# Attention scores as four products in array tiles of 64 rows and 64 columns, in a layer on eight cores

## The chip, the cores and the metric

One Trainium2 chip (trn2), all 8 cores, each running the same program on its own two sequences of the batch of 16. The metric is device time in microseconds (us) of the slowest core. TensorE, VectorE, ScalarE, GpSimd and SyncE are the engines; in rows of the profile they are PE (matmuls), PEld (its weight loads), DVE, ACT, POOL and SP.

## The reference

One transformer layer with 16 sequences of 2048 tokens and width 1024:

```python
x = x + attn(layernorm(x))     # 16 heads of 64, causal softmax, Wo, then a second layernorm inside
x = x + ffn(layernorm(x))      # hidden 3072, integer weights / 127, silu(gate) * up, down

scores = einsum('bhse,bhte->bhst', q, k)
scores = where(causal, scores / sqrt(64), -inf)
attn   = softmax(scores)
out    = einsum('bhst,bhte->bhse', attn, v)
y = x + heads @ Wo;  y = layernorm(y) * gamma + beta
```

## The kernel before, in words

A core has 4096 tokens in 8 chunks of 512; chunk g belongs to sequence g // 4. The attention part runs over the chunks, the feed-forward part follows and runs over the same chunks again with the weights held in the on-chip memory.

Attention goes in **steps**. A step is one pair of heads `pr` (8 pairs; the two heads of a pair lie in partitions 0 to 63 and 64 to 127 of `qb` and `kb`), one chunk of 512 queries, and one tile `tau` of 128 keys. There are 640 steps; where the key tile lies on the diagonal only 384, 256 or 128 of the 512 query columns are left (`width`). In a step

- `scores` (L470 to L484) makes, for each of the two heads, the product of 128 keys (stationary) and up to 512 queries (moving) over the 64 rows of the head. Its two products lie in two row tiles of TensorE, 64 rows by 128 columns each, and write the two banks of `spair[step % 2]`. Only the last one raises the semaphore `sc`;
- ScalarE takes both banks in one exponential, into `pb` (L863), and raises `ex`; on the diagonal VectorE multiplies with the mask (L741);
- `values` (L486 to L511) makes two products with the values (L504, into `p4`) and two with ones, for the sums (L509, into `p5`). They lie in two column tiles, 128 rows by 64 columns.

Two steps form a **block** on TensorE: two calls of `scores`, then a portion of filling, then the `values` of the two steps before. So scores wait for the exponential of two steps ago (L477), since there are two pairs of banks. The portions of filling are written out by a planner (`FILL`, `portions`): projections of q, k, v and Wo (`project`, L404, two column tiles of 128 by 64), the spreading of the reciprocal sums (L446), norms of q and k (L452, four column tiles of 128 by 32), a bound (L457) and transposes of the normed input (L464, 128 by 128). The order on each engine is fixed by the program; TensorE, VectorE, ScalarE and GpSimd run through the same list of portions.

The feed-forward part (L536, L542, L557) uses the full array, 128 by 128.

Of the kernel before, what the change touches and what calls it, by code (L numbers as in the profile page):

```python
# [79 lines left out]
def width(g, tau):  # L80

    j = tau - 4 * (g % 4)
    return (512, 0) if j <= 0 else (512 - 128 * j, 128 * j)


def first_step(g):
    return sum(8 * ntiles(c) for c in range(g))
# [95 lines left out]
def kent(seq, c, p):  # L183

    if seq == 0:
        return c * 8 + p
    return ((0, 1, 8, 9, 16, 17, 24, 25), (2, 3, 4, 5, 6, 7, 10, 11),
            (12, 13, 14, 15, 18, 19, 20, 21), (22, 23, 26, 27, 28, 29, 30, 31))[c][p]
# [24 lines left out]
def build_program():  # L213
# [18 lines left out]
    def at(name, shape, dtype, offset):  # L232
        return nc.alloc_sbuf_tensor_at(name, shape, dtype, offset=base + offset)
# [6 lines left out]
    kb = at("kb", [128, 32, 512], BF16, 65536)  # L240
    vb = at("vb", [128, 32, 512], BF16, 98304)
    zt = at("zt", [128, 8, 512], BF16, 131072)
    qb = at("qb", [128, QRING, 512], BF16, 139264)
# [63 lines left out]
    def qent(g, p):  # L307
        return (8 * g + p) % QRING
# [26 lines left out]
    with ExitStack() as stack:  # L335
# [7 lines left out]
        spair = [s01, s23]  # L343
# [38 lines left out]
        def _(pe):  # L382
# [11 lines left out]
            def all_emptied(f):  # L394

                pe.wait_ge(S.fed, EMPTIED[f][0])
                if EMPTIED[f][1]:
                    pe.wait_ge(S.fea, EMPTIED[f][1])
# [70 lines left out]
            def scores(step):  # L469
                g, pr, tau = TILE_OF[step]  # L470
                w, off = width(g, tau)
                if step == first_step(g):
                    all_emptied(GROUP_NO[g - 1, "v", 3])
                elif (pr, tau) == (4, 0):
                    all_emptied(GROUP_NO[g, "s", 1])
                if step >= 2:
                    pe.wait_ge(S.ex, step - 1)  # L477
                ke, qe, c = kent(g // 4, tau // 4, pr), qent(g, pr), 128 * (tau % 4)
                for h in range(2):
                    r = slice(64 * h, 64 * h + 64)  # L480
                    last = pe.matmul(spair[step % 2][:, h, 0:w], kb[r, ke, c:c + 128],  # L481
                                     qb[r, qe, off:off + w], start=True, stop=True,
                                     tile_position=(64 * h, 0), skip_group_check=True)
                last.then_inc(S.sc, 1)  # L484

            def values(t):  # L486
# [29 lines left out]
            for g in range(NCH):  # L516
                for m, portion in enumerate(PORTIONS[g]):
                    step = first_step(g) + 2 * m
                    scores(step)
                    scores(step + 1)  # L520
                    for kind, i, lo, hi in portion:
                        fill(g, kind, i, lo, hi)
                    if step >= 2:
                        values(step - 2)
                        values(step - 1)
            for t in range(NSTEP - 2, NSTEP):
                values(t)
            for c in range(NCH):
                pe.wait_ge(S.tev, 4 * (c + 1))
                for hc in range(NHC):  # L530
# [4 lines left out]
                    for dc in range(8):  # L535
                        last = pe.matmul(gbank[hc % 2], wg[hc][:, 128 * dc:128 * dc + 128],  # L536
                                         z2t[c % 2][:, dc, :], start=(dc == 0), stop=(dc == 7))
# [3 lines left out]
                    for dc in range(8):  # L541
                        last = pe.matmul(ubank[hc % 2], wu[hc][:, 128 * dc:128 * dc + 128],  # L542
                                         z2t[c % 2][:, dc, :], start=(dc == 0), stop=(dc == 7))
# [4 lines left out]
                for j in range(8):  # L548
# [3 lines left out]
                    for hc in range(NHC):  # L552
                        if j == 0:
                            pe.wait_ge(S.hm, NHC * c + hc + 1)
                            if c == 0 and hc % 8 == 0:
                                pe.wait_ge(d_wd[hc // 8], 128)
                        last = pe.matmul(dbank[j % 2][:], hb[hc][:, 128 * t:128 * t + 128],  # L557
                                         wd[hc][:, 512 * half:512 * half + 512], start=(hc == 0),
                                         stop=(hc == NHC - 1))
# [565 lines left out]
```

## Time and profile before

| | |
|---|---|
| median of 3 runs, us | 2105.16 (2104.72 to 2109.67) |
| the profiled execution: span of its slowest core, us | 2104.4 (cores from 2098.4 to 2104.4) |
| mean granted TensorE clock of the cores | 0.991 to 0.993 of full speed |
| instructions of the slowest core | 36671, of which 13088 matmuls and as many weight loads |
| attention part, first and last scores | 64.6 us and 1084.2 us from the start of the span |

The profile is of one execution. Its own time is listed by the span of its slowest core, 2104.4 us; the median of the timed runs is 0.8 us above that. Busy time of TensorE counts matmuls that overlap only once, and the end of a matmul in the record is modelled; starts are what can be compared. "Idle before, releaser" names what ended the idle time ahead of an instruction.

### The profile page before, as it was taken

The numbers are of one execution on the slowest core, as the hardware profiler recorded it, in microseconds if no ns is written. First come the engines' busy times: TensorE is split into PE (matmuls) and PEld (weight loads), VectorE is DVE, ScalarE is ACT, GpSimd is POOL, SyncE is SP. The second block draws the span as 40 slices with busy tenths as digits, with TensorE's granted clock in tenths as the row PEclk, the third lists the DMA queues.
The fourth block names the chain that finished last, engine by engine and source line by source line (L and its number), as shares of the span: only waits on it lengthen the run. The fifth ranks groups of instructions, "written<-read, shape, count | busy, mean of one in ns | idle before, by whom it ended". The sixth has DMA issues, their size and how long they took to land.

```text
span 2104.4 us, 36671 instructions; the slowest of 8 cores (2098.4 to 2104.4 us)
## 1 busy us (share of the span) xinstructions
PE 1966.2 (93%) x13088; PEld 892.9 (42%) x13088; DVE 812.7 (39%) x1360; ACT 838.0 (40%) x1177; POOL 283.9 (13%) x270
## 2 busy tenths in 40 slices
PE   4899999998988989999889999999999999999999
PEld 2444444443444444443334444444444444444444
DVE  3345637436557573642556312112121211212211
ACT  1466676776735667678763211010110101011010
POOL 5121213103123121331322000000000000000000
PEclk9999999999999999999999999999999999999999
DMA  9610302101103030143973520201102020110201
GB/s 191 118 31 22 111 21 71 62 12 61 64 28 118 24 111 11 46 111 56 151 160 80 121 71 6 95 1 65 36 24 77 6 95 1 55 46 6 85 1 50
DMA packets 61948, 131.76 MB, mean 63 GB/s; under 512 B 6864, under 2 KB 23504, under 8 KB 61776
## 3 DMA queue, kind: packets, MB, share of 16 engines
q1 hardware_dynamic: 46512, 101.80, 14.9%
q0 software_dynamic: 15264, 27.62, 8.3%
q8 instruction: 113, 1.85, 0.4%
q14 instruction: 59, 0.48, 0.1%
HBM read 115.07 MB, written 41.94 MB: 75 GB/s over the span
## 4 chain that ended last, share of the span: by engine, by line
PE 82%; issue 5%; ACT 5%; DVE 4%; DMA 2%; POOL 1%; ACTq 0%; DVEq 0%; SPq 0%; POOLq 0%
PE p L404 18%; PE s L536 16%; PE p L557 16%; PE s L542 16%; PE s L481 6%; PE p L504 5%; PE p L509 4%; ACT pb L863 4%; DMA wv_s<-wv 1%; DVE small L568 1%; PE p L464 1%; DVE pb L741 1%; DVE yb L635 1%; DVE yb L666 1%; PE p L446 0%
## 5 line engine op out<-in xcount | busy, mean ns | idle before, releaser
L863 ACT ACTIVATE pb<-s,small 128x1024 bf16<-128x1024 f32 (+3 forms) x640 | 593.8, 984 | 232.2 <-PE s L481 231.3
L875 ACT ACTIVATE sg<-s 128x512 f32<-128x512 f32 x192 | 114.6, 597 | 833.3 <-PE s L536 833.2
L536 PE MATMUL s<-z2t,fw 128*128 128x512 bf16 x1536 | 362.9, 379 | 0.0
L542 PE MATMUL s<-z2t,fw 128*128 128x512 bf16 x1536 | 362.8, 379 | 0.0
L557 PE MATMUL p<-fw,hb 128*128 128x512 bf16 x1536 | 332.8, 379 | 0.0
L767 DVE TENSOR_TENSOR hb<-sg,s 128x512 bf16<-128x512 f32 x192 | 132.0, 688 | 495.7 <-PE s L542 476.7
L504 PE MATMUL p<-pb,vb 128*64 128x512 bf16 (+3 forms) x1280 | 226.3, 352 | 29.8 <-DVE pb L741 17.2
L481 PE MATMUL s<-qb,kb 64*128 64x512 bf16 (+3 forms) x1280 | 191.8, 352 | 41.8 <-ACT pb L863 36.7
L557 PEld LDWEIGHTS p<-fw,hb 128*128 128x128 bf16 x1536 | 150.3, 98 | 181.2
L542 PEld LDWEIGHTS s<-z2t,fw 128*128 128x128 bf16 x1536 | 150.3, 98 | 181.2
L536 PEld LDWEIGHTS s<-z2t,fw 128*128 128x128 bf16 x1536 | 149.7, 98 | 181.9 <-issue 2.5
L509 PE MATMUL p<-pb,cb_s 128*64 128x512 bf16 (+3 forms) x1280 | 221.2, 349 | 0.0
L781 DVE SCALAR_TENSOR_TENSOR xr<-p,xr 128x512 f32<-128x512 f32 x64 | 44.3, 691 | 271.2 <-PE p L557 271.2
L404 PE MATMUL p<-wv_s,zt 128*64 128x512 bf16 x1024 | 131.3, 391 | 18.4 <-ACT vb L823 8.3
L404 PE MATMUL p<-zt,wk_s 128*64 128x512 bf16 x1024 | 131.9, 392 | 9.8 <-DVE yb L635 3.6
L404 PE MATMUL p<-wo_s,an 128*64 128x512 bf16 x1024 | 130.3, 387 | 4.4 <-ACT qb L823 2.3
L404 PE MATMUL p<-zt,wq_s 128*64 128x512 bf16 x1024 | 126.9, 386 | 2.1 <-DVE yb L635 1.1
L481 PEld LDWEIGHTS s<-qb,kb 64*128 64x128 bf16 x1280 | 52.1, 93 | 174.7 <-issue 168.0
L922 POOL TENSOR_TENSOR xr<-xr,bet 128x1024 f32<-128x1024 f32 x32 | 75.2, 2351 | 353.2 <-DVE yb L635 353.2
L504 PEld LDWEIGHTS p<-pb,vb 128*64 128x64 bf16 x1280 | 76.6, 110 | 100.2 <-issue 52.6
L916 POOL TENSOR_TENSOR sqb<-qb 128x512 bf16<-128x512 bf16 x64 | 81.4, 1280 | 237.9 <-ACT qb L823 131.1
L916 POOL TENSOR_TENSOR sqb<-kb 128x512 bf16<-128x512 bf16 x64 | 70.3, 1100 | 216.7 <-DVE kb L612 95.6
(61 smaller groups left out, 1267.6 us busy)
## 6 DMA issues: line engine op xcount, KB each, us to landing
xr<-x SPq DMA_DIRECT2D x67, 512.0 KB, 3.9
x<-xr SPq DMA_DIRECT2D x32, 512.0 KB, 2.8
o<-xr SPq DMA_DIRECT2D x32, 512.0 KB, 2.7
xin<-x SPq DMA_DIRECT2D x29, 512.0 KB, 3.7
z<-z2b SPq DMA_DIRECT2D x32, 256.0 KB, 2.2
zi<-z SPq DMA_DIRECT2D x128, 64.0 KB, 3.2
fw<-wg POOLq DMA_DIRECT2D x24, 256.0 KB, 15.0
fw<-wu POOLq DMA_DIRECT2D x24, 256.0 KB, 17.4
```

The lines of the kernel that those rows point to most:

```text
L404: last = pe.matmul(bank[r, :], w_of(dc)[:, r], rhs_of(dc), start=(dc == 0), stop=(dc == 7), tile_position=(0, 64 * h), skip_group_check=True)
L481: last = pe.matmul(spair[step % 2][:, h, 0:w], kb[r, ke, c:c + 128], qb[r, qe, off:off + w], start=True, stop=True, tile_position=(64 * h, ...
L504: pe.matmul(p4[r, off:off + w], vb[:, ve, hc:hc + 64], pb[t % NPB][:, h, 0:w], start=(tau == 0), stop=end, tile_position=(0, 64 * h), skip ...
L509: last = pe.matmul(p5[r, off:off + w], onesw(pr), pb[t % NPB][:, h, 0:w], start=(pr == 0 and tau == 0), stop=(pr == 7 and end), tile_posit ...
L536: last = pe.matmul(gbank[hc % 2], wg[hc][:, 128 * dc:128 * dc + 128], z2t[c % 2][:, dc, :], start=(dc == 0), stop=(dc == 7))
L542: last = pe.matmul(ubank[hc % 2], wu[hc][:, 128 * dc:128 * dc + 128], z2t[c % 2][:, dc, :], start=(dc == 0), stop=(dc == 7))
L557: last = pe.matmul(dbank[j % 2][:], hb[hc][:, 128 * t:128 * t + 128], wd[hc][:, 512 * half:512 * half + 512], start=(hc == 0), stop=(hc == ...
L767: v.tensor_tensor(hb[hc][:], sg[hc % 2][:], ubank[hc % 2], ALU.mult).then_inc(S.hm, 1)
L863: a.activation(pb[step % NPB][:, :, 0:w], spair[step % 2][:, :, 0:w], ACT.Exp, bias=bias[g % 2][:, pr:pr + 1], scale=0.125).then_inc(S.ex, 1)
L875: a.activation(sg[hc % 2][:], gbank[hc % 2], ACT.Silu, scale=1.0 / 127.0).then_inc(S.silu, 1)
L916: g_.tensor_tensor(sqb[:, i % 4, :], src, src, ALU.mult).then_inc(S.sq, 1)
L922: g_.tensor_tensor(xr[t % 3][:], xr[t % 3][:], bet[:], ALU.add).then_inc(S.xb, 1)
```

## The change

In `scores`, each of the two products of 64 rows and 128 columns becomes two products of 64 rows and 64 columns. The 128 keys are split in two halves of 64, and each half is written to its own 64 partitions of the same bank. The semaphore rises on the last of the four.

```diff
                 for h in range(2):
                     r = slice(64 * h, 64 * h + 64)
-                    last = pe.matmul(spair[step % 2][:, h, 0:w], kb[r, ke, c:c + 128],
-                                     qb[r, qe, off:off + w], start=True, stop=True,
-                                     tile_position=(64 * h, 0), skip_group_check=True)
+                    for j in range(2):
+                        o = slice(64 * j, 64 * j + 64)
+                        last = pe.matmul(spair[step % 2][o, h, 0:w], kb[r, ke, c + 64 * j:c + 64 * j + 64],
+                                         qb[r, qe, off:off + w], start=True, stop=True,
+                                         tile_position=(64 * h, 64 * j), skip_group_check=True)
                 last.then_inc(S.sc, 1)
```

## Rows read from the trace of the kernel before

**Rows 1.** The page: busy time, and the chain that ended last.

```profile
PE 1966.2 (93%) x13088; PEld 892.9 (42%) x13088; DVE 812.7 (39%) x1360; ACT 838.0 (40%) x1177; POOL 283.9 (13%) x270
...
PE 82%; issue 5%; ACT 5%; DVE 4%; DMA 2%; POOL 1%; ACTq 0%; DVEq 0%; SPq 0%; POOLq 0%
PE p L404 18%; PE s L536 16%; PE p L557 16%; PE s L542 16%; PE s L481 6%; PE p L504 5%; PE p L509 4%; ACT pb L863 4%; DMA wv_s<-wv 1%; DVE small L568 1%; PE p L464 1%; DVE pb L741 1%; DVE yb L635 1%; DVE yb L666 1%; PE p L446 0%
```

**Rows 2.** Busy time by stretches: one of attention, one of feed-forward.

```profile
core 7: us, PE busy (x) PEld busy (x) DVE busy (x) ACT busy (x) POOL busy (x), PEclk, DMA share, GB/s
...
300.00:500.00 200.00, 185.90 (x1638) 82.11 (x1636) 105.22 (x185) 147.80 (x181) 41.58 (x25) 1.00 0.12 41
...
1300.00:1500.00 200.00, 200.00 (x929) 90.67 (x927) 43.36 (x59) 20.30 (x34) 0.00 (x0) 1.00 0.16 53
```

**Rows 3.** Timeline of TensorE's matmuls, 701.0 to 703.3 us: start, length of the run.

```profile
701.19 0.40 PE L452 MATMUL p<-sqb,cb_s 128*32 128x512 bf16 x4
701.52 0.41 PE L504 MATMUL p<-pb,vb 128*64 128x512 bf16 x2
701.76 0.38 PE L509 MATMUL p<-pb,cb_s 128*64 128x512 bf16 x2
701.98 0.38 PE L504 MATMUL p<-pb,vb 128*64 128x512 bf16 x2
702.19 0.38 PE L509 MATMUL p<-pb,cb_s 128*64 128x512 bf16 x2
702.51 0.55 PE L481 MATMUL s<-qb,kb 64*128 64x512 bf16 x4
702.99 0.62 PE L404 MATMUL p<-wv_s,zt 128*64 128x512 bf16 x4
```

**Rows 4.** The same timeline from 702.98 us, with the second step by itself.

```profile
702.73 0.33 PE L481 MATMUL s<-qb,kb 64*128 64x384 bf16 x2
```

**Rows 5.** Who waited for whom: us in total, times, longest us.

```profile
ACT pb L863 <- PE s L481: 231.3, 219, 4.6
...
PE s L481 <- ACT pb L863: 36.7, 76, 2.2
```

**Rows 6.** Timelines of TensorE and ScalarE, 930 to 936 us.

```profile
931.72 0.39 PE L481 MATMUL s<-qb,kb 64*128 64x512 bf16 x2
932.72 0.39 PE L481 MATMUL s<-qb,kb 64*128 64x512 bf16 x2 [0.61 <-ACT pb L863]
...
934.89 0.61 PE L481 MATMUL s<-qb,kb 64*128 64x512 bf16 x4
935.43 0.84 PE L404 MATMUL p<-zt,wq_s 128*64 128x512 bf16 x6
...
930.46 4.12 ACT L863 ACTIVATE pb<-s,small 128x1024 bf16<-128x1024 f32 x4
935.44 1.11 ACT L863 ACTIVATE pb<-s,small 128x1024 bf16<-128x1024 f32 x1 [0.85 <-PE s L481]
```

**Rows 7.** Timeline of all engines, 700 to 712 us: two rows of weight loads.

```profile
701.19 0.10 PEld L452 LDWEIGHTS p<-sqb,cb_s 128*32 128x32 bf16 x4 [0.41 <-issue]
...
702.50 0.11 PEld L481 LDWEIGHTS s<-qb,kb 64*128 64x128 bf16 x4 [0.41 <-issue]
```

**Rows 8.** Groups of weight loads by line: busy us, mean ns.

```profile
L504 PEld LDWEIGHTS p<-pb,vb 128*64 128x64 bf16 x1280 | 76.6, 110 | 100.2 <-issue 52.6
...
L481 PEld LDWEIGHTS s<-qb,kb 64*128 64x128 bf16 x1280 | 52.1, 93 | 174.7 <-issue 168.0
...
L452 PEld LDWEIGHTS p<-sqb,cb_s 128*32 128x32 bf16 x128 | 3.4, 93 | 14.9 <-issue 14.8
```

**Rows 9.** Timeline of TensorE's matmuls, 316.2 to 316.8 us.

```profile
316.14 0.61 PE L481 MATMUL s<-qb,kb 64*128 64x512 bf16 x4
316.68 0.34 PE L464 MATMUL p<-cb_s,zb 128*128 128x128 bf16 x3
```

**Rows 10.** Timeline of TensorE's weight loads, 702.4 to 703.3 us.

```profile
702.99 0.36 PEld L404 LDWEIGHTS p<-wv_s,zt 128*64 128x64 bf16 x6 [0.37 <-issue]
```

**Rows 11.** Groups of matmuls by line and shape: the scores.

```profile
L481 PE MATMUL s<-qb,kb 64*128 64x512 bf16 x896 | 153.5, 385 | 29.0 <-ACT pb L863 24.5 <-ACT vb L823 2.0 <-DVE vb L615 0.4
...
L481 PE MATMUL s<-qb,kb 64*128 64x384 bf16 x128 | 21.1, 323 | 4.7 <-ACT pb L863 4.5
...
L481 PE MATMUL s<-qb,kb 64*128 64x256 bf16 x128 | 18.3, 282 | 2.3 <-ACT pb L863 2.2
...
L481 PE MATMUL s<-qb,kb 64*128 64x128 bf16 x128 | 14.4, 219 | 5.9 <-ACT pb L863 5.5
```

## Prediction

> **What bounds the kernel now.** I read the page first, then the stretches, then the order of TensorE's work around one block of scores, then who waits for whom.
>
> The page says that the matmul row of TensorE is busy 93% of the span and that the chain of work that ended last runs through TensorE for 82%, through ScalarE for 5% and through "issue" for 5%. The scores (L481) have 6% of that chain and the exponentials that read them (L863) 4% [rows 1]. Two stretches tell how full TensorE really is [rows 2]: in the feed-forward part 929 products of 512 columns pass in 200 us, 0.215 us each, with no hole. In the attention part there are holes, and some are at the scores.
>
> The timeline of TensorE shows them [rows 3]. A row there is a run of like products, with its first start; between starts I subtract. Two products in the two column tiles of the value step (L504, L509) start together and the next pair follows 0.21 to 0.22 us later, so two tiles run side by side in the time of one product. The scores do the same with two row tiles. But wherever the shape of the tiles changes, 0.1 us goes missing: from the last pair of L509 at 702.19 to the first scores at 702.51 are 0.32 us, of which 0.215 are columns. On the way out, the second step's pair, 384 columns wide, starts at 702.73 [rows 4] and L404 at 702.99: 0.26 us, of which 384 columns are 0.16 (three quarters of 0.215). So a block of scores (two steps, then the filling, then the values) pays about 0.1 us at each side, and all 320 blocks do.
>
> ScalarE is the other limit, and only in places. It waited 219 times, 231 us in all, for scores; the scores waited 76 times, 37 us, for an exponential [rows 5]. In a stretch where they do, a second pair of scores starts 1.00 us after the first, right when ScalarE goes on without a pause [rows 6]: there a few hundredths more on TensorE cost nothing.
>
> **The change.** Each of the 640 steps issues four products of 64 rows and 64 columns in place of two of 64 rows and 128 columns, so 1280 more matmuls and 1280 more weight loads. Nothing moves between engines or queues, no wait is added, the semaphore still rises once a step, on the last product. Columns streamed by a tile, bytes, the exponentials and the masks stay.
>
> Term 1, the columns themselves: **0**, if the four tiles run side by side. The nearest row with four tiles is the norm product L452, 128 rows by 32 columns: its four products take 0.40 us as recorded, first start to last end, where a pair of L509 takes 0.38 and a pair of scores 0.39, and its four loads take 0.10 us together at 93 ns each [rows 3, 6 to 8]. So four pairs of load and product are issued within about 0.01 us; issuing eight instructions more in a block is no bound.
>
> Term 2, the weight loads. A load of the scores, 128 columns wide, is recorded at 93 ns, one of 64 columns in the value step at 110 ns, although it is half as wide [rows 8]. The loads of a later product lie beside the running one, so what counts is the second set after a change of tile shape. With 64-column loads it starts 0.24 us after the first (L504 at 701.52, L509 at 701.76), with the scores' loads 0.22 us (702.51 and 702.73) [rows 3, 4]. I take +0.02 us a block: the new loads are 64 columns wide, so the value step is the nearest. By the Trainium skill (TensorEngine Tiling, Restrictions and Gotchas) column tiling rules out the fast weight load. The trace agrees, 110 ns against 93 for half the columns; by this the change gives up the quick loads that the scores have today, and it speaks against it.
>
> Term 3, the change of shape at either side. It does not go away: the trace has a case where only the rows change, from the scores to the transposes L464 (64 by 128 to 128 by 128), and there a block takes 0.54 us from its first start to what follows (316.14 to 316.68), just as a block that goes on with L404 (934.89 to 935.43) [rows 6, 9]. Only the columns change between L452 and L504, and this takes 0.33 us from first start to first start, 0.12 over the columns, where a pair of scores leaves 0.10 to 0.11 [rows 3, 4]. So after four tiles the way out is 0.00 to 0.02 us longer; I take +0.01.
>
> Sum for a block on the path: +0.03 us, bounds 0.00 (loads and way out as now) and 0.06 (0.02 for the second set, 0.02 for the way out, and 0.02 more if the third and fourth load of the second set come as late again).
>
> How many blocks are on the path: the scores' 6% of 2104.4 us are 126 us, and a block holds 0.54 us, so 234 blocks; from the other side, L863's 4% are 84 us of the path, two exponentials of 1.11 us for a block [rows 6], so 38 blocks are ScalarE's and 282 remain. I take 250. The cover of the others is the 37 us of waits for exponentials [rows 5], 0.48 us each, so it lasts. The dearer scores also come to ScalarE later, but its 231 us of waits are the same path seen from the other side and are not added.
>
> 250 x 0.03 = **+7.5 us**. The profiled execution spans 2104.4 us, the median of the runs is 2105.2, so 0.8 lie around the span or between runs: 2104.4 + 7.5 + 0.8 = 2112.7, and I say 2112.5. The bounds give 2105 to 2120. A measurement of this kernel can tell about 0.3%, 6.3 us, from no change, so the likeliest case lies on that line.
>
> **The rivals.**
>
> *Hidden or free (same):* the four tiles cost what two do, 0.00 to 0.01 us a block, at most 250 x 0.01 = 2.5 us, 2105 to 2108. For it: four loads are issued in the time of one [rows 7]. Against: the 0.24 us after each change into 64-column tiles [rows 3].
>
> *The second set's loads aren't hidden (slower):* no row has two sets of four tiles in succession; in the value step a load passes one waiting product, here the last would have to pass three. If they wait for the running products, the second set comes 0.1 us late, the length of one load [rows 8], about what a change of shape costs [rows 3]: 250 x 0.10 = 25 us, 2130. The Trainium skill (TensorE: Matmul & The Clock Gate, Part 3) says that a weight load overlaps a running product only when it is for other rows, and the new tiles share their rows in twos. Against it: in L404 two column tiles share all rows, and the loads of the next pair still begin while the first pair runs, six within 0.36 us [rows 10].
>
> *Two rounds (slower):* the pairs of column tiles over 64 rows run after each other. Then the scores' columns are streamed twice: 448 steps of 512 columns at 0.215 us, and 64 each at 384, 256 and 128 columns [rows 11], 96 + 21 = 117 us, of which 250 of 320 blocks on the path, 91 us: 2197. Against it: four tiles in L452, two and two in every other form.
>
> *The switch gets cheaper (faster):* this is the one on the other side. The new tiles have the 64 columns of those in the steps ahead of and behind them; if the change at either side of a block took less than its 0.1 us, the block would gain instead of lose. It decides from 0.04 us saved a block, since 0.03 are lost; if both sides went wholly, 0.2 us less 0.03 over 250 blocks are 42 us, 2063, and half of that is 2087. The same end comes in part from shorter tiles that drain sooner. Against it: changing rows alone costs 0.1 us at L464 [rows 9], changing columns alone 0.12 after L452 [rows 3].
>
> **How the numbers follow.** The forecast, 0.01 to 0.06 us a block, 0.70, cut in the middle by the line of 0.3% and so 0.35 same and 0.35 slower; hidden or free 0.10, same; loads not hidden 0.11, slower; two rounds 0.04, slower; cheaper switch 0.05, faster. Together faster 0.05, same 0.45, slower 0.50. The range takes the forecast with its bounds and half of the dearer loads, 2104.5 to 2127; outside stay the two rounds, the cheaper switch and the upper half of the loads, some 0.15.
>
> **What the profile of the changed kernel would show.** L481 with 2560 products and 2560 loads, 64 by 64, loads near 110 ns. In a block of 512 columns twice, what follows the scores starts 0.57 us after their first start, not 0.54 (0.54 to 0.55: hidden; 0.64: loads not hidden; 0.97: two rounds; under 0.5: cheaper switch), with the way in still 0.31 to 0.32. ScalarE's waits for L481 rise by some 7 us, the feed-forward part keeps its 0.215 us a product. I am wrong if the span moves by more than 15 us, or if it moves while the block stays at 0.54, which would put the cause outside the scores.

## The result and the profile after

The changed kernel took 2112.9 us (median of seven executions) against 2105.7 for the kernel before, +7.2 us, ratio 1.003 with a 95% interval of 1.0019 to 1.0041. In some executions the cores of one die show a lower granted clock and the time is longer; with these left out, as in every difference below, the median of the changed kernel is 2111.5 us and the rise 5.8 us, while the ratios are recorded by means, which stand above the medians where one mild case stayed in (e5_twice_first, e6_twice_second, e10_eight_again). A second set gave 2113.9 against 2105.7, +8.1 us, 1.0038 (1.0025 to 1.0052). The forecast was 2112.5, +7.5 on its own terms; measured is a rise of 6 to 8 us.

The page of the changed kernel: busy time, the chain that ended last, and the groups of the scores and of the exponentials.

```profile
span 2111.4 us, 39231 instructions; the slowest of 8 cores (2105.1 to 2111.4 us)
...
PE 1975.4 (94%) x14368; PEld 903.5 (43%) x14368; DVE 815.0 (39%) x1360; ACT 838.3 (40%) x1177; POOL 283.9 (13%) x270
...
PE 82%; issue 5%; ACT 5%; DVE 4%; DMA 2%; POOL 1%; ACTq 0%; DVEq 0%; SPq 0%; POOLq 0%
...
L865 ACT ACTIVATE pb<-s,small 128x1024 bf16<-128x1024 f32 (+3 forms) x640 | 594.1, 984 | 238.8 <-PE s L483 237.6
...
L483 PE MATMUL s<-qb,kb 64*64 64x512 bf16 (+3 forms) x2560 | 201.0, 362 | 41.0 <-ACT pb L865 35.8
...
L483 PEld LDWEIGHTS s<-qb,kb 64*64 64x64 bf16 x2560 | 62.5, 104 | 174.7 <-issue 168.1
```

There are 2560 products and 2560 loads of 64 by 64, a load recorded at 104 ns where the 128 columns took 93 [rows 8]. The exponentials' own time is what it was, the shares of the chain have not moved, but ScalarE's waits for scores went from 231.3 us [rows 5] to 237.6, +6.3 us, where the span of the slowest core rose by 7.0: this one number holds nearly the whole change. The feed-forward part is as before:

```profile
1300.00:1500.00 200.00, 200.00 (x928) 90.62 (x927) 43.41 (x59) 20.30 (x34) 0.00 (x0) 1.00 0.16 53
```

One block of scores, the same as that of [rows 3] (a step of 512 columns, one of 384, then L404), in the timeline of TensorE of the changed kernel:

```profile
707.75 0.38 PE L511 MATMUL p<-pb,cb_s 128*64 128x512 bf16 x2
708.06 0.57 PE L483 MATMUL s<-qb,kb 64*64 64x512 bf16 x8
708.57 1.92 PE L404 MATMUL p<-wv_s,zt 128*64 128x512 bf16 x16
```

The same timeline from 708.55 us, which splits off the second step, then ScalarE's in the changed kernel and in the kernel before:

```profile
708.30 0.33 PE L483 MATMUL s<-qb,kb 64*64 64x384 bf16 x4
```

```profile
708.64 1.11 ACT L865 ACTIVATE pb<-s,small 128x1024 bf16<-128x1024 f32 x1 [0.86 <-PE s L483]
```

```profile
703.05 1.11 ACT L863 ACTIVATE pb<-s,small 128x1024 bf16<-128x1024 f32 x1 [0.83 <-PE s L481]
```

The way in is 0.31 us (0.32 before), the second set starts 0.24 us after the first (0.22 before), L404 follows 0.27 us after that (0.26), so the block takes 0.51 us where it took 0.48. A block of two full steps takes 0.56 us (0.54 in [rows 6]):

```profile
701.57 0.63 PE L483 MATMUL s<-qb,kb 64*64 64x512 bf16 x8
702.13 0.62 PE L404 MATMUL p<-zt,wk_s 128*64 128x512 bf16 x4
```

The rows round to 10 ns. From the starts themselves, over all 320 blocks of a core and with the columns taken off, the median extra is: second set 12 ns late before and 26 now; last product of a set 4 ns behind the first before and 10 now; way in 98 and 95; from the block's first start to what follows, over the columns, 109 and 129. So a block costs TensorE 20 ns more. ScalarE sees more than that: where it waited for a block's first scores (219 times), its exponential started a median of 547 ns after the first product before and 577 now, 30 ns later.

The weight loads of the same block, all eight of them, in the timeline of the changed kernel:

```profile
708.06 0.14 PEld L483 LDWEIGHTS s<-qb,kb 64*64 64x64 bf16 x8 [0.41 <-issue]
```

They are over by 708.20, also those of the second set, which starts at 708.30. So the second set does not wait for its own loads. The first set is recorded as starting 2 ns after its loads start, though a load is recorded at 104 ns: its loads are the ones with nothing to hide behind, and what they take shows up as the distance to the second set. The two runs that bear on this are e1_half and e4_mixed below.

### The profile page after: what moved, and what is told of

The parts are those of the page before. It is cut to its first block, busy times and chain, and to the rows that moved or that the text cites. A ratio compares the mean times of both kernels' runs of the same rounds, so it can differ in the third digit from the quotient of the medians.

```text
span 2111.4 us, 39231 instructions; the slowest of 8 cores (2105.1 to 2111.4 us)
## 1 busy us (share of the span) xinstructions
PE 1975.4 (94%) x14368; PEld 903.5 (43%) x14368; DVE 815.0 (39%) x1360; ACT 838.3 (40%) x1177; POOL 283.9 (13%) x270
## 4 chain that ended last, share of the span: by engine, by line
PE 82%; issue 5%; ACT 5%; DVE 4%; DMA 2%; POOL 1%; ACTq 0%; DVEq 0%; SPq 0%; POOLq 0%
PE p L404 18%; PE s L538 16%; PE p L559 16%; PE s L544 16%; PE s L483 6%; PE p L506 5%; PE p L511 4%; ACT pb L865 4%; DMA wv_s<-wv 1%; DVE small L570 1%; DVE pb L743 1%; PE p L464 1%; DVE yb L637 1%; PE p L446 0%; DVE yb L668 0%
## 5 line engine op out<-in xcount | busy, mean ns | idle before, releaser
L865 ACT ACTIVATE pb<-s,small 128x1024 bf16<-128x1024 f32 (+3 forms) x640 | 594.1, 984 | 238.8 <-PE s L483 237.6
L483 PE MATMUL s<-qb,kb 64*64 64x512 bf16 (+3 forms) x2560 | 201.0, 362 | 41.0 <-ACT pb L865 35.8
L404 PE MATMUL p<-wv_s,zt 128*64 128x512 bf16 x1024 | 131.0, 390 | 17.6 <-ACT vb L825 8.4
L404 PE MATMUL p<-zt,wk_s 128*64 128x512 bf16 x1024 | 132.1, 393 | 9.2 <-DVE yb L637 3.6
L483 PEld LDWEIGHTS s<-qb,kb 64*64 64x64 bf16 x2560 | 62.5, 104 | 174.7 <-issue 168.1
L404 PE MATMUL p<-wo_s,an 128*64 128x512 bf16 x1024 | 129.7, 386 | 4.4 <-ACT qb L825 2.2
L404 PE MATMUL p<-zt,wq_s 128*64 128x512 bf16 x1024 | 126.7, 386 | 2.1 <-DVE yb L637 1.1
```

Source lines behind the costliest of these rows:

```text
L404: last = pe.matmul(bank[r, :], w_of(dc)[:, r], rhs_of(dc), start=(dc == 0), stop=(dc == 7), tile_position=(0, 64 * h), skip_group_check=True)
L483: last = pe.matmul(spair[step % 2][o, h, 0:w], kb[r, ke, c + 64 * j:c + 64 * j + 64], qb[r, qe, off:off + w], start=True, stop=True, tile_ ...
L865: a.activation(pb[step % NPB][:, :, 0:w], spair[step % 2][:, :, 0:w], ACT.Exp, bias=bias[g % 2][:, pr:pr + 1], scale=0.125).then_inc(S.ex, 1)
```

## The experiments

Times are differences of medians against the kernel before, run beside each. Starts quoted to the nanosecond are medians over a core's blocks, as above. The last column gives the slowest core of the profiled execution and in brackets the range over its eight cores.

| run | products a step | us, and ratio (95%) | second set late, ns | last after first product, ns | first product to exponential, ns | ScalarE's wait for scores, us |
|---|---|---|---|---|---|---|
| before | 2, 64 by 128 | 0 | 12 | 4 | 547 | 231.3 (231.0 to 231.9) |
| the change | 4, 64 by 64 | +5.8, 1.003 (1.0019 to 1.0041) | 26 | 10 | 577 | 237.6 (235.8 to 237.9) |
| e1_half | 2, 64 by 64 | +4.8, 1.0023 (1.0014 to 1.0032) | 26 | 3 | 561 | 235.1 (232.3 to 235.2) |
| e2_eight | 8, 64 by 32 | +9.7, 1.0045 (1.0032 to 1.0058) | 12 | 23 | 597 | 239.7 (239.7 to 241.5) |
| e8_two32 | 2, 64 by 32 | -0.5, 1.0001 (0.9992 to 1.001) | 12 | 3 | 547 | 231.0 (230.9 to 231.8) |
| e3_order | 4, other order | +7.7, 1.0035 (1.0022 to 1.0048) | 26 | 10 | 577 | 239.1 (235.6 to 239.2) |
| e9_change_again | 4, 64 by 64 | +8.1, 1.0038 (1.0025 to 1.0052) | 26 | 10 | 577 | 237.4 (236.8 to 238.7) |
| e10_eight_again | 8, 64 by 32 | +9.5, 1.006 (1.0037 to 1.0083) | 12 | 23 | 597 | 240.7 (240.0 to 241.1) |

**Half the products: is it the width of a load or the number of instructions?** The scores of the upper 64 keys are left out.

```diff
-                    for j in range(2):
+                    for j in range(2 if step < first_step(1) + 2 else 1):
```

> Two products of 64 rows by 64 columns a step, for the lower 64 keys alone; the scores of the upper 64 keys of each tile are left out (from the second chunk on, the exponential reads old values there). As many products and loads as before, but the loads are 64 columns wide. Theory (the width of the load sets the delay of the second set): the second step's pair starts 0.24 us after the first as in the changed kernel, not 0.227, the last product of a set starts 4 ns after the first, a block of two full steps takes 0.55 to 0.56 us against 0.54 before and 0.56 changed, time +3 to +5 us, ratio 1.002. Rival (the number of instructions sets it): block and time as before, 0.54 us and 1.000.

Timeline of TensorE in this run, from two windows, and ScalarE's:

```profile
706.26 0.56 PE L483 MATMUL s<-qb,kb 64*64 64x512 bf16 x4
706.75 1.92 PE L404 MATMUL p<-wv_s,zt 128*64 128x512 bf16 x16
```

```profile
706.50 0.33 PE L483 MATMUL s<-qb,kb 64*64 64x384 bf16 x2
```

```profile
706.82 1.11 ACT L865 ACTIVATE pb<-s,small 128x1024 bf16<-128x1024 f32 x1 [0.84 <-PE s L483]
```

No more instructions than before, and the second set still comes 0.24 us after the first. The number of instructions is out as its cause, the 64-column load stays. The block is 0.49 us, ScalarE starts 0.56 us after the first product (0.54 before, 0.58 changed), time +4.8 us.

The exponential also tells which load it is. It reads the first set alone, whose last product starts no later than before (3 ns after the first), and still it comes 14 ns later (561 against 547), as much as the second set does (26 against 12). So the first set itself is held after its recorded start, by the 64-column loads that follow the change of shape.

**Twice the products, loads half as wide.**

```diff
-                    for j in range(2):
-                        o = slice(64 * j, 64 * j + 64)
+                    for j in range(4):
+                        o = slice(32 * j, 32 * j + 32)
...
-                                         tile_position=(64 * h, 64 * j), skip_group_check=True)
+                                         tile_position=(64 * h, 32 * j), skip_group_check=True)
```

> Eight products of 64 rows by 32 columns a step, twice the instructions of the changed kernel, each load half as wide as there. Theory (load width for the delay, number of products for the stagger): the second set again 0.227 us after the first as before, but the last product of a set starts some 23 ns after the first (3.3 ns for each), block 0.56 us, ratio 1.003. Rival (instructions cost): what going from two to four products cost comes twice again, block 0.60 us or more, +20 us, ratio 1.01.

```profile
708.45 0.57 PE L483 MATMUL s<-qb,kb 64*32 64x512 bf16 x16
708.95 1.92 PE L404 MATMUL p<-wv_s,zt 128*64 128x512 bf16 x16
```

```profile
708.67 0.35 PE L483 MATMUL s<-qb,kb 64*32 64x384 bf16 x8
```

```profile
709.04 1.12 ACT L865 ACTIVATE pb<-s,small 128x1024 bf16<-128x1024 f32 x1 [0.87 <-PE s L483]
```

Second set after 0.22 us, as before the change; way out 0.28; block 0.50. Every step of the theory holds on TensorE, and the rival's 0.60 us and 1.01 do not. But the time, 1.0045, is above the 1.003 that I had written: with the same 20 ns on TensorE as the change it costs more than the change. The exponential points to the reason: it starts 0.59 us after the first product, 50 ns later than before, against the change's 30.

**Two products in the small tiles, as a control.** The scores of 96 of 128 keys are left out.

```diff
-                    for j in range(4):
+                    for j in range(4 if step < first_step(1) + 2 else 1):
```

> Two products of 64 rows by 32 columns a step, for the lowest 32 keys of each tile alone; the scores of the other 96 keys are left out (from the second chunk on). Quick loads and no stagger, so of the run with eight products only the tile shape is left. Theory S (a step costs what its last tile starts later, since the exponential waits for it, and what the loads delay the second set): block 0.54 us as before, time within 1 us of before, 1.000. Rival (64 by 32 tiles cost by themselves): part of the eight products' +9 us stays, 1.002 or more.

```profile
701.68 0.55 PE L483 MATMUL s<-qb,kb 64*32 64x512 bf16 x4
702.16 1.92 PE L404 MATMUL p<-wv_s,zt 128*64 128x512 bf16 x16
```

```profile
702.22 1.11 ACT L865 ACTIVATE pb<-s,small 128x1024 bf16<-128x1024 f32 x1 [0.83 <-PE s L483]
```

Block 0.48, exponential after 0.54 us, time 1.0001: as before in all. The shape of the tiles costs nothing by itself, and what the eight products cost is all their number.

> The changed kernel once more, on the chip of its neighbours here. Theory S: +6 to +7 us, 1.003; half of it from the late second set (the run with 64-column loads alone gave +5, that is an upper bound), half from the stagger.

> Eight products in 64 by 32 tiles once more, beside the run with two in such tiles. Theory S: all of the difference between the two comes from the stagger of 20 ns a step, +6.4 us if it counted once a block and up to twice that if both steps' exponentials start later on the path: 1.003 to 1.006, above the changed kernel. Rival: 1.002 or less, so that the first reading was noise.

Both came again, +8.1 and +9.5 us; the rival reading of noise is out for the eight. That the eight cost more than the four rests on ScalarE's waits, 239.7 to 241.5 us over the sixteen cores of two runs against 235.6 to 239.2 over the twenty-four of three; the intervals of the times overlap.

**The other order of the four.**

```diff
-                for h in range(2):
-                    r = slice(64 * h, 64 * h + 64)
-                    for j in range(2):
-                        o = slice(64 * j, 64 * j + 64)
+                for j in range(2):
+                    o = slice(64 * j, 64 * j + 64)
+                    for h in range(2):
+                        r = slice(64 * h, 64 * h + 64)
```

> The four products of the change in the other order: both heads for the lower 64 keys, then both for the upper. Theory: nothing changes against the changed kernel, block 0.56 us, ratio 1.003, since loads of all four tiles lie beside each other. Rival (a load waits for the load ahead of it when both are for the same rows): here neighbours have other rows, so block falls to 0.54 to 0.55 and the ratio to 1.000 to 1.001.

1.0035, and the same gaps to the nanosecond. A load does not wait for the one ahead of it over the same rows.

**A change of columns inside the block:** first step two products of 64 by 128, second four of 64 by 64.

```diff
+                wide = 128 if step % 2 == 0 else 64
...
-                    for j in range(2):
-                        o = slice(64 * j, 64 * j + 64)
+                    for j in range(128 // wide):
+                        o = slice(wide * j, wide * j + wide)
```

> First step of a block as before (two tiles of 64 by 128), second as changed (four of 64 by 64), so that a change of columns alone stands inside the block. Theory (every change of tile shape drains for 0.1 us, whichever side of the tile changes): second set 0.31 us after the first, block 0.64 us, 0.1 us more than before on some 250 blocks of the path, +25 us, 1.012 (up to 1.015 if all 320 are on it). Rival (a change of columns alone is free, so that neighbours in 64 column tiles could save it): block 0.54 to 0.56, ratio up to 1.003.

```profile
715.04 0.68 PE L484 MATMUL s<-qb,kb 64*128 64x512 bf16 x6
715.65 1.92 PE L404 MATMUL p<-wv_s,zt 128*64 128x512 bf16 x16
```

```profile
715.36 0.36 PE L484 MATMUL s<-qb,kb 64*64 64x384 bf16 x4
```

The second set comes after 0.32 us instead of 0.22, the block takes 0.61 us instead of 0.48. Rows stay and only columns change, and the 0.1 us is paid: the cheaper switch is out. But the time rose by 18.0 us against this set's 2105.0 (1.0083, 1.0068 to 1.0098), not by 25. A block's 0.124 us (median) on all 320 blocks are 40 us, so 45% of it reached the end. The forecast's 250 blocks, 78%, are too many for a delay of this size.

This run shows once more whose load is seen. What follows the second set's last product comes 115 ns over the columns, where it is 92 in the changed kernel. The second set is the same four products of 64 by 64 in both, but here it stands behind a change of shape, and its loads have nothing to hide behind.

The exponential of a block's first step is not delayed in this run (547 ns). ScalarE's waits for scores:

```profile
ACT pb L867 <- PE s L484: 241.9, 224, 4.7
```

They rose by 10.6 us where the span of the slowest core rose by 17.1. A delay that comes behind a block's first step is found only in part in these waits.

**How much of a delay on TensorE reaches the end?** The products of the first or of the second step of each block are issued twice, to the same result.

```diff
-                for h in range(2):
+                for h in [0, 1] * (2 if step % 2 == 0 else 1):
```

> The kernel before, with both score products of the first step of each block issued twice (same result, 62 us more of columns, 0.216 us in most blocks), so that work ahead of the block's wait for an exponential is doubled. Theory W (that wait covers what is ahead of it): some 100 blocks that wait there hide it, so +62 less about 22, +40 us, 1.019; in the chunks whose blocks wait it costs far less than 0.2 us a block. Theory C (a block whose scores wait is ScalarE's and hides whatever its scores cost): the same +40 here; it is told apart by the next run.

> The kernel before, with both score products of the second step issued twice (55 us more of columns). Theory W: nothing covers what follows the wait, so nearly all of it is on the path, +50 to +55 us, 1.024 to 1.026, also in the chunks whose blocks wait. Theory C: the waiting blocks hide it as in the run before, +33 to +35 us, 1.016.

First step: 2145.1 against 2105.7, +39.5 of 62 us (1.0205, 1.0174 to 1.0236), 64%. Second: 2137.2, +31.5 of 55 us (1.017, 1.0137 to 1.0202), 57%. Theory W, that only what stands ahead of the block's wait is covered, falls: it asked for 50 to 55 in the second run. C asked for 40 and 33 to 35 and fits: a delay is hidden on either side of the wait. Both totals say how much passes, not which blocks let it pass; counted in whole blocks, they are 183 to 204 of 320, not 250. The waits for scores of the first run:

```profile
ACT pb L863 <- PE s L481: 269.5, 232, 5.1
...
PE s L481 <- ACT pb L863: 23.9, 61, 2.2
```

ScalarE waits 38.2 us more, the rise of the time again, and the scores' own wait fell from 36.7 to 23.9.

**Fewer changes of shape.** The transposes L464 in column tiles like their neighbours', on the kernel before.

```diff
-                        last = pe.transpose(tb[:, 128 * dc:128 * dc + 128],
-                                            zb[:, i, 128 * dc:128 * dc + 128], ident)
+                        for h in range(2):
+                            at_h = 128 * dc + 64 * h
+                            last = pe.matmul(tb[64 * h:64 * h + 64, 128 * dc:128 * dc + 128],
+                                             zb[:, i, at_h:at_h + 64], ident, start=True, stop=True,
+                                             is_transpose=True, tile_position=(0, 64 * h),
+                                             skip_group_check=True)
```

> The kernel before, with each 128 by 128 transpose of the filling made as two in column tiles of 128 by 64, the shape of its neighbours, so that 29 of 770 changes of tile shape go. Theory (0.1 us for each): 3 us less, 2102, ratio 0.9985 to 0.999. Rival (the 64-column loads of the transposes, whose products have only 128 columns, are no longer hidden): 256 pairs each some 10 to 30 ns longer, +3 to +8 us, so no gain or a loss.

Timeline of TensorE in this run, then that of the kernel before around the same product:

```profile
179.29 0.64 PE L466 MATMUL p<-cb_s,zb 128*64 128x128 bf16 x16
179.76 0.38 PE L446 MATMUL p<-inv,cb_s 128*64 128x512 bf16 x2
```

```profile
181.48 0.62 PE L464 MATMUL p<-cb_s,zb 128*128 128x128 bf16 x8
182.03 0.41 PE L446 MATMUL p<-inv,cb_s 128*64 128x512 bf16 x2
```

From the first transpose to L446 are 0.47 us instead of 0.55, so 0.08 is saved at this place, 2.3 us if it is the same at all 29. The time was 2104.0 against 2105.7, 0.9997 (0.9988 to 1.0006): a gain of this size is neither shown nor excluded, and the rival's +3 to +8 us are out.

## Why the prediction came out, point by point

- **Term 1, four tiles side by side:** right. A set takes the time of one product; two rounds are out.
- **Term 2, the late second set, +0.02:** nearly right in size, 0.24 against 0.22 us, 14 ns by the starts, and right that the 64-column load brings it: e1_half has it without more instructions, and e2_eight, with narrower loads, is back at 0.22. But it is the load of the first set, the one behind the change of shape, and not of the second. That matters for ScalarE, which reads the first set and so starts 14 ns later too. The recorded length of a load does not give the delay: 32-column loads are recorded at 89 ns, 64-column ones at 104, 128-column ones at 93. The Trainium skill's rule (TensorEngine Tiling, Restrictions and Gotchas), no fast weight load in column tiles, fits the 64-column tiles here. The 32-column tiles are column tiles as well and show no more delay than before, 12 ns, with half of the 64 columns to load; that this is the reason is not shown.
- **Term 3, the way out, +0.01:** half missed. The stagger of the products gives 6 ns; the rest of the way out did not grow. The block is +20 ns, where the forecast had +30.
- **250 blocks on the path:** too many for a delay of 0.1 to 0.2 us. The step read the chain's shares (234 to 282 blocks); doubling the first or the second step's products let 57 to 64% through, 183 to 204 blocks, and e4_mixed 45%. For a delay as short as the change's it is not shown to be too many: in e1_half TensorE's order and the exponential are both 14 ns late, and ScalarE's waits rose by 3.6 us (median over the cores), which is what 257 blocks would give.
- **"The dearer scores also come to ScalarE later, but its 231 us of waits are the same path seen from the other side and are not added":** this is the step that failed. The exponential of a block's first step moved by 30 ns, 14 of them by the load and some 16 with the two products more, where TensorE's own order of work moved by 20. Take a as the number of blocks (in thousands) that pass on TensorE's delay and b as those that pass on the exponential's, and ScalarE's waits, median over the cores, as the measure: e1_half, 14 ns each, 14(a + b) = 3.6; the eight products, 20 ns and 50, 20a + 50b = 9.2; so a = 0.12 and b = 0.14. For the change this gives 6.5 us, measured 5.8 and 6.0. From the slowest cores alone, with 3.8 and 8.4, a is 0.17 and b 0.10, and the change 6.4 against 6.3. So the sum holds and its division does not: a moves by a third with the choice of cores. The long delays don't confirm it either, since e5_twice_first made both late by 216 ns and passed on 204 blocks' worth, not 257. That the exponential's delay counts beside TensorE's is shown by e2_eight and e10_eight_again, which cost TensorE the 20 ns of the change and ScalarE 3 us more of waits; how many blocks take either way stays open.
- So the forecast of +7.5 us met a rise of 6 to 8 in part by luck. A block's price in TensorE's order was too high (0.03 for 0.02), the number of blocks for the longer delays too (250 for some 190), by which the sum would be 4 to 5 us, and the path over the exponential, which had been left out, made up for it.
- **The rivals:** hidden or free allowed 0.01 us a block and 2.5 us; the block's 20 ns and the lower ends of the intervals, 4.0 and 5.3 us, are above that. Loads not hidden is out, with the block at 0.56 and not 0.64 us: the loads of the second set passed the products waiting ahead of them and ended about 0.1 us before that set started. A cheaper switch is out by e4_mixed, and by the way in, 95 ns after 98. The Trainium skill's rule (TensorE: Matmul & The Clock Gate, Part 3) that a load overlaps only products of other rows does not hold for these tiles: the second set's loads ran beside the first set's products over the same rows.
- **Left open:** part of the rise is the clock. In the stretch from 355 to 370 us the granted clock had a mean of 0.89 on six of the eight cores of the changed run, which is some 1.6 us each; before it was 1.00 on all eight. In e9_change_again it was 0.89 on all eight, in e8_two32, which took no longer than the kernel before, on two. Inside this stretch the clock stood at the lower of its two levels, 1.2 GHz (0.50), for some 3 us, after TensorE had waited 2.34 us for VectorE; the kernel before waited 2.35 us at the same place and stayed at the upper level. Other stretches make up for most of it: from 70 to 1120 us the missing clock is worth 11.8 us before and 12.4 changed (mean over the cores), 0.6 us of the rise. Whether the change brings this stretch about was not settled.

The slowest core, before and changed (columns as in [rows 2]):

```profile
355.00:370.00 15.00, 11.81 (x103) 5.00 (x100) 10.83 (x16) 8.47 (x12) 6.89 (x5) 1.00 0.37 125
```

```profile
355.00:370.00 15.00, 11.44 (x102) 4.80 (x100) 9.57 (x14) 8.52 (x11) 6.44 (x4) 0.89 0.36 123
```

Within it, of the changed kernel, the part at the lower level and the wait ahead of it:

```profile
363.60:365.30 1.70, 1.70 (x13) 0.49 (x14) 0.00 (x0) 0.95 (x1) 0.78 (x1) 0.50 0.55 222
```

```profile
361.84 0.49 PE L506 MATMUL p<-pb,vb 128*64 128x512 bf16 x2 [2.34 <-DVE an L736]
```

## What to carry to other kernels

Cutting a product into more tiles of the array that still run side by side gained nothing here, where the streamed columns stay, and it cost twice: the set behind a change of tile shape waits for its 64-column loads, which delays both the next set and the reader, and the reader waits some 8 ns for each product more. Price a change on TensorE for both of its readers, the next product in its order and the engine that waits for the result. Measure how many repetitions lie on the path by adding a piece of known length, since the chain's shares gave a fifth to over a third too many for 0.2 us here, and take a length near that of the change, as other lengths passed on other shares. When a forecast meets the result, check its terms all the same: here one was too high, one was too high at least for longer delays, and one was missing.

## What the runs showed of the hardware that was not expected

- Products in different tiles start 3.3 ns apart, two, four or eight of them, but the result is ready later by more: with eight in place of two, and equally quick loads, the last product starts 20 ns later and the exponential 50 ns later. That is some 8 ns for each product more, and from two to four products of 64 columns it is the same (561 to 577 ns).
- The set behind a change of shape is held by its own loads, after its recorded start. Seen in the distance to the second set this was 12 ns with 128-column loads in row tiles, 26 ns with 64-column loads and 12 ns with 32-column loads. The loads of the second set itself, recorded at about 0.1 us, cost nothing.
- A change of tile shape costs 91 to 105 ns beyond the columns, whether rows, columns or both change (medians by pair of shapes). The kernel before has 770 of them, nearly all in the attention part, some 73 us of TensorE's order; how much of that would reach the end is not shown.
